# Attention over 128-node graphs: probabilities transposed on VectorE in 32x32 blocks and placed by DMAs, where TensorE transposed them

## The diff under test

For units 0 to 14 (all but the last), GpSimd multiplies by the inverse sums, VectorE transposes each 128x128 matrix as 32x32 blocks into `turned_probs`, and four DMAs for each half of a unit write the blocks to `probsT`. The columns of the masks and of K are permuted so that the moved rows come out in the order of V. ScalarE takes the Q and V evictions from VectorE. The attention output reads `probsT` in strips of 32 columns. Unit 15 goes the old way. The programs of all engines are reordered: the attention output of a unit comes at the end of the next iteration (in iterations 2 to 5, two units late).

```diff
     LAST = NU - 1
+    FIRST_T = LAST
+    BLK = 32
     FINAL = NB - GB
...
+        turned_probs = sb("turned_probs", [P, 2, P // BLK, GB // 2, HC, BLK])
...
+        def probsT_blocks():
+
+            return probsT[:].rearrange("p h q -> p (h q)").rearrange(
+                "p (n a i j c) -> p n a i j c", n=2, a=P // BLK, i=GB // 2, j=HC)
 
...
+            def move_blocks(u, half):
+                sp.wait_ge(turned, GB * u + 2 * half + 2)
+                if u == 0:
+                    sp.wait_ge(xT_lo_first, KC)
+                else:
+                    sp.wait_ge(o_done, u)
+                for a in range(P // BLK):
+                    sp.dma_start(probsT_blocks()[:, half, a, :, :, :].rearrange("p i j c -> p (i j c)"),
+                                 turned_probs[BLK * a:BLK * (a + 1), half, :, :, :, :].rearrange(
+                                     "p b i j c -> p (b i j c)")).then_inc(moved[half], 16)
...
+                if u <= FIRST_T:
+                    move_blocks(u - 1, 0)
...
+                if u <= FIRST_T:
+                    move_blocks(u - 1, 1)
...
-                nc.gpsimd.tensor_scalar(mask_add[:, g % 2, i, :], adj_in[:, i, :], 0.0, MASKED,
+                nc.gpsimd.tensor_scalar(mask_add[:, g % 2, i, :].rearrange("p (b r) -> p b r", r=BLK),
+                                        adj_in[:, i, :].rearrange("p (r b) -> p b r", r=BLK), 0.0, MASKED,
                                         ALU.is_equal, ALU.mult).then_inc(mask_ready, 1)
...
+            def normalise(u, i):
+                two = u % 2
+                pool.wait_ge(inv_ready, GB * u + i + 1)
+                nc.gpsimd.tensor_tensor(probs[two][:, heads(i), :], probs[two][:, heads(i), :],
+                                        inv_sum[:, two, heads(i)].unsqueeze(2).broadcast_to([P, HC, S]),
+                                        ALU.mult).then_inc(probs_ready, 1)
...
+                if u < FIRST_T:
+                    normalise(u, 0)
+                if o_batch(u - 1, B) is not None:
+                    inverse_deviation(o_batch(u - 1, B))
+                if u < FIRST_T:
+                    normalise(u, 1)
...
+                    inverse_deviation(o_batch(u, A))
+                if u < FIRST_T:
+                    normalise(u, 2)
+                if u == 2:
+                    w_low(O, 3)
+                if u < FIRST_T:
+                    normalise(u, 3)
...
+                to, of = k_all[:, u % 2, :], kq_bank[:]
+                if u < FIRST_T:
+                    to = to.rearrange("p (i b r) -> p i b r", i=GB, r=BLK)
+                    of = of.rearrange("p (i r b) -> p i b r", i=GB, r=BLK)
+                nc.scalar.activation(to, of, ACT.Identity, bias=bias(K, c)).then_inc(k_ready, 1)
...
+            def q_out(u):
+                c = u % KC
+                act.wait_ge(q_done, u + 1)
+                upto(act, scores_done, u - 1)
+                nc.scalar.activation(q_all[:, u % 2, :], qk_bank(u, Q)[:], ACT.Identity,
...
+            def v_out(b, slot):
+                act.wait_ge(v_done, b + 1)
+                upto(act, o_done, KC * ((b - V_SLOTS) // GB + 1))
...
+                nc.scalar.activation(v[:, b % V_SLOTS, :], pT_bank[slot][:], ACT.Copy).then_inc(v_ready, 1)
...
             def probsT_out(u, i):
-                act.wait_ge(pT_done, GB * u + i + 1)
-                if u == 0:
-                    act.wait_ge(xT_lo_first, KC)
-                upto(act, o_done, u)
+                act.wait_ge(pT_done, t_count(u, i))
+                act.wait_ge(o_done, u)
...
             for u in range(2, LAST):
+                if u > KC + 1:
+                    oT_high(u - 2)
+                k_out(u + 1)
+                exps(u, 0)
+                exps(u, 1)
+                if u <= KC + 1:
+                    oT_high(u - 2)
+                evict_v(u, A)
+                exps(u, 2)
+                q_out(u + 1)
+                exps(u, 3)
                 for g, c in splits_x(u):
...
+                evict_v(u, B)
...
-            def q_out(u):
-                c = u % KC
-                dve.wait_ge(q_done, u + 1)
-                upto(dve, scores_done, u - 1)
-                nc.vector.tensor_scalar(q_all[:, u % 2, :], qk_bank(u, Q)[:], bias(Q, c), SCALE,
-                                        ALU.add, ALU.mult).then_inc(q_ready, 1)
...
-            def normalise(u, i):
+            def inverse_sums(u, i):
                 two = u % 2
                 dve.wait_ge(exp_ready, GB * u + i + 1)
                 nc.vector.reciprocal(inv_sum[:, two, heads(i)], exp_sum[:, two, heads(i)]).then_inc(inv_ready, 1)
+
+            def turn(u, i):
+
+                half = i // 2
+                dve.wait_ge(probs_ready, GB * u + i + 1)
+                upto(dve, moved[half], 64 * u)
+                nc.vector.transpose(turned_probs[:, half, :, i % 2, :, :].rearrange("p b j c -> p j b c"),
+                                    probs[u % 2][:, heads(i), :].rearrange("p j (b c) -> p j b c", c=BLK)
+                                    ).then_inc(turned, 1)
...
             for u in range(2, LAST):
-                if u > 2:
-                    evict(u - 1, B)
-                for b in o_batches(u - 1):
-                    moments_of(b)
-                    mean_and_variance(b)
-                for b in o_batches(u - 1):
-                    result(b)
-                if u == FINAL + 1:
-                    for b in range(FINAL, NB):
-                        rows_low(b)
-                masked_maxima(u, 0)
-                if u < LAST - 1:
-                    masked_maxima(u, 2)
-                    q_out(u + 1)
-                else:
-                    masked_scores(u, 2)
-                    masked_scores(u, 3)
-                    maxima(u, 2)
-                    q_out(u + 1)
-                    maxima(u, 3)
-                oT_low(u - 1)
-                normalise(u, 0)
-                normalise(u, 1)
-                if u < LAST - 1:
-                    evict(u, A)
-                    normalise(u, 2)
-                    normalise(u, 3)
+                if u > KC + 1:
+                    oT_low(u - 2)
+                masked_scores(u, 0)
+                maxima(u, 0)
+                masked_scores(u, 1)
+                maxima(u, 1)
+                turn(u - 1, 3)
+                statistics_of(u - 1, B)
+                masked_scores(u, 2)
+                maxima(u, 2)
+                if u < FIRST_T:
+                    inverse_sums(u, 0)
+                masked_scores(u, 3)
+                maxima(u, 3)
+                residual_of(u, A)
+                statistics_of(u, A)
+                if u <= KC + 1:
+                    oT_low(u - 2)
+                if u < FIRST_T:
+                    inverse_sums(u, 1)
+                    turn(u, 0)
+                    if u < LAST - 1:
+                        result_of(u - 1, B)
+                    inverse_sums(u, 2)
+                    turn(u, 1)
+                    residual_of(u, B)
+                    inverse_sums(u, 3)
+                    if u < LAST - 1:
+                        result_of(u, A)
+                    turn(u, 2)
+            oT_low(LAST - 2)
             masked_scores(LAST, 0)
+            maxima(LAST, 0)
...
                 for i in range(GB) if half is None else (2 * half, 2 * half + 1):
-                    pe.wait_ge(pT_ready, GB * u + i + 1)
+                    if u < FIRST_T:
+                        pe.wait_ge(moved[i // 2], 64 * (u + 1))
+                    else:
+                        pe.wait_ge(pT_ready, t_count(u, i))
                     for j in range(HC):
                         h = HC * c + j
+                        right = (probsT_blocks()[:, i // 2, :, i % 2, j, :] if u < FIRST_T
+                                 else probsT[:, HC * i + j, :])
                         last = nc.tensor.matmul(ot_bank(u, half)[DH * j:DH * (j + 1), i * S:(i + 1) * S],
                                                 v[:, (GB * g + i) % V_SLOTS, DH * h:DH * (h + 1)],
-                                                probsT[:, HC * i + j, :],
+                                                right,
                                                 start=True, stop=True, tile_position=(0, DH * j))
...
             for u in range(1, LAST):
-                k_of(u + 1)
-                if u == 2:
-                    attention_out(0)
-                probs_transposed(u - 1, 0)
-                probs_transposed(u - 1, 1)
-                scores_of(u)
-                probs_transposed(u - 1, 2)
-                probs_transposed(u - 1, 3)
+                if 2 < u <= KC + 1:
+                    k_of(u + 1)
+                    scores_of(u)
+                else:
+                    scores_of(u)
+                    k_of(u + 1)
+                if 1 < u <= KC + 1:
+                    attention_out(u - 2)
+                fill(u, A)
                 q_of(u + 1)
-                if u > 1:
+                fill(u, B)
```

(224 more changed lines are left out.)

147 lines of the change are left out of this document (64 added, 83 removed).

## The computation

```python
def ref(x, mask, Wq, bq, Wk, bk, Wv, bv, Wo, bo):     # x: 128 x 128 x 512, 16 heads of 32
    q, k, v = heads(x @ Wq + bq), heads(x @ Wk + bk), heads(x @ Wv + bv)
    scores = einsum('bhqd,bhkd->bhqk', q, k) / sqrt(32)
    scores = where(mask[:, None] == 0, -inf, scores)
    attn = softmax(scores, axis=-1)
    out = einsum('bhqk,bhkd->bhqd', attn, v)
    return out.transpose(0, 2, 1, 3).reshape(b, s, 512) @ Wo + bo
result = layernorm(x + ref(x, adj, ...))
```

## Where the time went without the edit

| | |
|---|---|
| median of 3 runs | 265.46 us (264.75 to 265.92) |
| profiled execution | 264.5 us, span of the slowest core 262.7 us |
| TensorE (PE) busy | 252.2 us, 96% of the span |
| VectorE (DVE) busy | 207.1 us, 79% |
| ScalarE (ACT) busy | 176.8 us, 67% |
| GpSimd (POOL) busy | 61.2 us, 23% |
| DMA | 18.48 MB, 22.9% of 16 engines on the main queue |
| chain that ended last | TensorE 85%, VectorE 4%, DMA 3%, ScalarE 2% |

### Its profile

How to read it: one execution, slowest core, us unless ns; L and a number is a source line. 1 busy time by engine, 2 the same in 40 slices (tenths; PEclk the granted TensorE clock), 3 DMA queues, 4 the chain that set the end, 5 groups by cost and what they waited for, 6 DMA issues and landing times.

```text
span 262.7 us, 5773 instructions; the slowest of 8 cores (261.8 to 262.7 us)
## 1 busy us (share of the span) xinstructions
PE 252.2 (96%) x2084; PEld 205.6 (78%) x2084; DVE 207.1 (79%) x387; ACT 176.8 (67%) x648; POOL 61.2 (23%) x83
## 2 busy tenths in 40 slices
PE   7899999999999999999999999999999999998990
PEld 7678888888888878788887878888787888876870
DVE  1649999878959598987949599895959899899644
ACT  3658696898669493837849483865929676689532
POOL 1030100039530703013260431108900100200003
PEclk9999999999999999999999999999999999999997
DMA  6999001405030230303040110405200010200104
GB/s 145 279 293 337 29 4 43 119 0 132 29 105 0 65 107 29 106 0 92 0 132 0 41 53 0 134 0 133 70 2 1 2 40 0 82 1 4 40 2 160
DMA packets 11837, 18.48 MB, mean 70 GB/s; under 512 B 1440, under 2 KB 3488, under 8 KB 11808
## 3 DMA queue, kind: packets, MB, share of 16 engines
q1 hardware_dynamic: 11520, 17.57, 22.9%
q10 hardware_dynamic: 288, 0.52, 0.5%
HBM read 13.90 MB, written 4.19 MB: 69 GB/s over the span
## 4 chain that ended last, share of the span: by engine, by line
PE 85%; DVE 4%; DMA 3%; SPq 3%; ACT 2%; issue 1%; POOL 0%; POOLq 0%; DVEq 0%; ACTq 0%
PE kq_bank L713 29%; PE pT_bank L713 29%; PE pT_bank L789 11%; PE scores L774 6%; PE oy_bank L806 5%; DMA probs<-Wv 3%; PE scores L713 2%; ACT probs L410 1%; SPq L244 1%; SPq L240 1%; DVE moments L598 1%; DVE probs L559 1%; DVE neg_max L545 1%; SPq L237 1%; PE kq_bank L806 1%
## 5 line engine op out<-in xcount | busy, mean ns | idle before, releaser
L410 ACT ACTIVATE probs<-probs,neg_max 128x128 f32<-128x128 f32 x256 | 99.0, 390 | 5.7 <-DVE neg_max L545 5.7
L537 DVE TENSOR_TENSOR probs<-scores,mask_add 128x512 f32<-128x512 f32 x64 | 41.1, 684 | 21.2 <-PE scores L774 11.7
L559 DVE TENSOR_TENSOR probs<-probs,inv_sum 128x512 f32<-128x512 f32 x64 | 47.7, 745 | 2.2
L410 ACT ACTIVATION_READ_ACCUMULATOR probs<-probs,neg_max 128x1 f32 x256 | 48.4, 189 | 0.0
L420 ACT ACTIVATE probsT<-pT_bank 128x512 f32<-128x512 f32 x64 | 34.8, 595 | 17.3 <-PE pT_bank L789 17.3
L403 ACT ACTIVATE k_all<-kq_bank,bias_cols 128x512 f32<-128x512 f32 x16 | 11.0, 685 | 44.3 <-PE kq_bank L713 44.1
L545 DVE TENSOR_REDUCE neg_max<-probs 128x4 f32<-128x512 f32 x64 | 40.8, 676 | 0.0
L789 PE MATMUL pT_bank<-ident,probs 128*128 128x128 f32 x256 | 34.6, 276 | 0.7 <-DVE probs L559 0.7
L789 PEld LDWEIGHTS pT_bank<-ident,probs 128*128 128x128 f32 x256 | 28.5, 140 | 5.8 <-DVE probs L559 1.3
L335 POOL TENSOR_TENSOR var_eps<-mean_var,eps 128x1 f32<-128x1 f32 x12 | 2.3, 189 | 119.3 <-DVE mean_var L602 119.3
L713 PE MATMUL kq_bank<-xT_hi,wk_hi 128*128 128x512 f32 x64 | 25.5, 399 | 1.2 <-DVE xT_lo L515 1.1
(11 more groups left out here) (116 smaller groups left out, 442.8 us busy)
## 6 DMA issues: line engine op xcount, KB each, us to landing
rows<-x SPq DMA_DIRECT2D x16, 256.0 KB, 4.3
result<-rows SPq DMA_DIRECT2D x14, 256.0 KB, 2.2
x_raw<-xT SPq DMA_DIRECT2D x8, 256.0 KB, 2.8
probsT<-xT SPq DMA_DIRECT2D x4, 256.0 KB, 6.2
adj_in<-adj SPq DMA_DIRECT2D x16, 64.0 KB, 6.0
probs<-Wv SPq DMA_DIRECT2D x4, 256.0 KB, 8.3
rows<-xT SPq DMA_DIRECT2D x4, 256.0 KB, 7.8
probs<-Wk SPq DMA_DIRECT2D x2, 256.0 KB, 5.4
```

The source lines that it names most:

```text
L410: last = nc.scalar.activation(probs[two][:, h, :], probs[two][:, h, :], ACT.Exp, bias=neg_max[:, two, h:h + 1], accum_out=exp_sum[:, two, ...
L537: nc.vector.tensor_tensor(probs[u % 2][:, heads(i), :], scores[:, :, i * S:(i + 1) * S], mask_add[:, g % 2, i, :].unsqueeze(1).broadcast_t ...
L559: nc.vector.tensor_tensor(probs[two][:, heads(i), :], probs[two][:, heads(i), :], inv_sum[:, two, heads(i)].unsqueeze(2).broadcast_to([P, ...
```

## Forecast, written ahead of the run

TensorE was taken as the bound; removing 240 transposes gives 25.5 us, less 5 us for waits, start and last unit: 265.5 - 20.5 = 245 us, 238 to 259 us in eight of ten cases.

## On the chip

The edit saved 10.7% of the run time.

The kernel takes 237.4 us (236.96 to 237.63) against 265.7 us beside it on the same chip: ratio 0.8933, 95% interval 0.8899 to 0.8968. Now and then a run of any of these kernels falls into a slower state, with a lower clock on one half of the chip; every time here is the median of the fast runs.

What follows compares the result with a forecast made beforehand.

Steps and rivals of the forecast that it cites:

- What bounds the kernel: Middle of the program: TensorE is busy all the time and stays the bound at 227 us, above VectorE's 182 us.
- The size of the removed term: TensorE's path: eight probability transposes take 0.85 us to the next matmul, so 240 of the 256 are worth about 25.5 us.
- The 5 us taken back: Deducted from the 25.5 us for VectorE's in-order waits on GpSimd, the start and the last unit, leaving 20.5 us.
- An average load of 11.4 of 14.2 us a unit: Over 16 units VectorE keeps 11.4 us a unit, TensorE 14.2; at that margin VectorE's waits on GpSimd will cost some.
- VectorE was put at about 182 us: VectorE, from 207 us: loses 44.7 us of multiplications and 22.8 us of evictions, takes on 42 us of block transposes.
- a block transpose, priced by its neighbours at near 0.7 us: VectorE's 60 block transposes: no row prices one; like other passes over 128x512, near 0.7 us each, adding 42 us.
- GpSimd's multiplications were put at 79 us: GpSimd: 60 multiplications at its addition's price, 1318 ns, add 79 us to 61 us, still far from full.
- The way to the slower side, a transpose of three passes: VectorE: block transposes of 2.1 us make it 266 us and the bound; kernel about 275 us; slower in all 0.13.
- the order, put at nothing: Reordered loop: it only has to keep TensorE fed; no gain of its own was counted in the 245 us.

## Looking back

### Why the prediction was right in its mechanism and wrong in two terms

**What bounds the kernel: right.** The forecast said that TensorE is busy all the time in the middle, that its 240 probability transposes are what the change takes off the path, and that the work put elsewhere stays below it. This is the main cause: with 240 idle transposes put back on TensorE and all else as in the change, the kernel took 264.0 us, against 237.4 us with the change and about 265 us before. So 26.6 of the 28.3 us come back with TensorE's transposes. Some of that is a wait on the slowest core, 1.9 us for the moved blocks in the trace; on the middle core (the median of the eight spans), which goes from 234.8 to 259.9 us, the transposes are worth 25.1 us.

**The size of the removed term: near, and partly by luck.** The forecast took 0.85 us for eight transposes, from their start to the next matmul, and 25.5 us for all; they measured 25.1 to 26.6 us. Two errors stood against each other. The block taken was the cheaper of two in an iteration, the one followed by a projection; the block that leads into the scores held TensorE for 0.97 us (118.39 to 119.36 us in the trace before). Late in the loop an iteration takes 15.09 us with the transposes put back and 13.26 us without, and fifteen times these 1.83 us would be 27.5 us. But the early iterations gave less: the one that begins at the second unit's scores took 42.55 - 28.63 = 13.92 us with them and 40.17 - 26.65 = 13.52 us without. The Trainium skill, page TensorEngine Tiling (Array Packing), section Key Properties, says that changing the tiling mode drains the engine. The trace agrees in kind: from one projection matmul to the next 0.22 us pass (124.63 to 124.85 us in the trace after), from the last one to the attention output, with its 32-column tiles, 0.32 us.

**The 5 us taken back: wrong; this is the step that failed most.** "VectorE's in-order waits on GpSimd will cost some", the forecast said, and took off 5 us for these waits, the start and the last unit. Without VectorE's block transposes and without the DMAs that place them, the kernel took 236.5 us: only 0.9 us less, inside the intervals, and 1.4 us less on the middle core. The last unit should not have been in these 5 us at all, since its 16 transposes were already left out of the 240. VectorE does wait, 2.4 us for GpSimd and 2.0 us for the moves, but on its own time; in the middle TensorE's loop repeats every 13.26 us with no gap. What hides it is, by the program, the order: the attention output of a unit comes after the next unit's projections and fills. An average load of 11.4 of 14.2 us a unit was read as a thin margin, and it was a wide one: with every block transpose done twice VectorE was busy 13.05 of 13.26 us and a late iteration did not get longer; the kernel took 242.2 us, and what it lost it lost in a few early iterations, at the end and, on the slowest core, at the start.

**The other sums.** VectorE was put at about 182 us and has 187.2; a block transpose, priced by its neighbours at near 0.7 us, takes 693 ns. The Trainium skill, page Vector Engine (DVE) Microarchitecture Reference, section 3.8 (The reshape front-end and per-opcode configuration), says that the 32x32 transpose sustains one element a cycle in each lane, and the trace fits that: the pass costs about what the mask addition over the same 128x512 does (671 ns). No run here shows the rate itself. GpSimd's multiplications were put at 79 us and took 63.4 us, 1061 ns each. The way to the slower side, a transpose of three passes, did not happen.

**What the forecast had as only a remark: the order, put at nothing.** It said that "the reordered loop only has to keep TensorE fed". With all transposes put back, the new order, with VectorE's relief and the added work in it, was still about 1 us faster than the kernel before, 2.4 us on the middle core. The forecast had these together at 5 us slower. That makes some 6 us of the 7.6 us by which the forecast missed, and the transposes, at 26.6 where it had 25.5 us, make one more. The order also decides what the removal pays. With the old order and VectorE's old work kept, and only the transposes and the copies behind them left out, the kernel took 249.0 us: 16.2 us of the gain, not 28.3. There VectorE, busy 12.25 of 13.40 us, came late with the last Q eviction; TensorE waited 4.1 us, and ran at half its clock for 3 us after that. With VectorE's multiplications left out as well it took 241.8 us, and still waited 2.0 us at the same place. So of the 11.6 us that separate the bare removal from the change, about 7 us went with VectorE's multiplications; the other 4 to 6 us belong to the old order and to the evictions and copies that VectorE kept in it, and these were not told apart. The two halves need each other: without the removal, the new order and the relief are worth only 1 to 2.4 us.

### What to carry to other kernels

When one engine is busy all the time, price what leaves it over its whole stream, and not by one block or one period of it: here thirty of the cheaper blocks made 25.5 us, fifteen late periods 27.5 us, and putting the work back cost 25.1 to 26.6 us. Look at the middle core beside the slowest, too: a wait of one core can stand in the time of all. Taking work off that engine pays in full only if the next engine's queue order can follow the shorter period: look for the eviction that stands behind the others in its queue, above all in the last iteration. Before time is taken off for waits, ask whose waits they are: those of an engine with slack cost nothing as long as the bound one does not wait for it.

### What the runs showed of the hardware that was not expected

GpSimd's two passes over 128x512 float32 do not cost the same: 1061 ns for the multiplication by an inverse sum that is repeated over 128 columns, 1290 ns for an addition of two full operands. Whether the operand or the operation makes the difference, no run tells apart.

A VectorE pass gets longer beside some of GpSimd's work. The scaling of the result rows took 547 ns on average before and takes 911 ns now. In the timeline of the change, and then in that of the kernel before:

```profile
121.90 1.04 POOL L384 TENSOR_TENSOR probs<-probs,inv_sum 128x512 f32<-128x512 f32 x1
121.97 1.25 DVE L724 TENSOR_SCALAR rows<-rows,mean_var,rstd 128x512 f32<-128x512 f32 x1
...
118.27 0.75 POOL L322 TENSOR_SCALAR mask_add<-adj_in 128x128 f32<-128x128 int32 x1
118.33 0.55 DVE L607 TENSOR_SCALAR rows<-rows,mean_var,rstd 128x512 f32<-128x512 f32 x1 [0.95 <-POOL rstd L338]
```

The pass that starts 0.07 us after GpSimd's multiplication takes 1.25 us; before, where it started 0.06 us after GpSimd's mask pass, it took 0.55 us. So it is the kind of GpSimd's work that counts here. The Trainium skill, page SBUF — State Buffer, section Who interferes with whom, says that VectorE's scalar passes can need a port pair that GpSimd shares, and that the one that comes second is blocked until the first is done. Beside the multiplication the trace agrees that it is held up, but it ends 0.28 us after GpSimd, sooner than a full pass of 0.55 us behind it would; beside the mask pass it is not held up at all.

A wait of TensorE can cost more than itself. In the old order without the transposes it stood idle 4.1 us, and for the 3 us that followed the granted clock was 0.50, where it had been 1.00. With VectorE's multiplications left out as well it stood idle 2.0 us at the same place, and 1.3 us after work began again the clock fell to 0.50 too, again for about 3 us: half the wait was followed by a slow stretch as long.
